# A causal convolution that reads its projection from PSUM, with the old group's share summed by GpSimd

### What does this kernel compute?

```python
def causal_conv1d(x, w, b):          # x: (B, T, D), w: (D, 4)
    T, k = x.shape[1], w.shape[1]
    xp = jnp.pad(x, ((0, 0), (k - 1, 0), (0, 0)))
    y = b
    for j in range(k):
        y = y + xp[:, j:j + T, :] * w[:, j]
    return y
q = l2norm(silu(causal_conv1d(x @ Wq, cq_w, cq_b)))   # k likewise; v without l2norm
# then, per time step: S += k (v - k S) beta;  o = q S;  norm, gate, @ Wo
```

### What does the change do?

`raw` is gone. VectorE's steps read the bank itself: the tap with lag n adds the bank's columns 0 to 256-n to the columns n to 256 of `acc`. What the old group's kept columns give to the first three columns is summed by GpSimd once per group for all six items (`sum_history`, queued before the key norms of the group before), and VectorE adds it to each item in one operation of 128x6. A bank is now released by the last convolution step and not by the tap, and the banks of `g0` and `y0` change places. `hist_summed` starts with one count for the first group, whose sum is zero.

```diff
-        bank_no = {... "x1 k1 gram0 y0", "x0 k0 v0 g0", ...}
+        bank_no = {... "x1 k1 gram0 g0", "x0 k0 v0 y0", ...}
-                emptied[f"{name}{n}"] = (tap_made, 0, 2 * (2 * t + n) + 2)
-        emptied["k0"] = (tap_made, -1, 2)
+                emptied[f"{name}{n}"] = (conv_made, 0, STEPS * (2 * t + n + 1))
+        emptied["k0"] = (conv_made, -1, STEPS)
...
 def first_tap(g, item):                                  # ScalarE
-    act.wait_ge(conv_made.sem, conv_made.after(g, 6 * (item - 1)))
-    kept = hist[:, t, 2 * half:2 * half + 2]
-    act.wait_ge(hist_moved.sem, hist_moved.after(back(g, 1), item + 1))
-    act.activation(raw[item % 2][:, :, 0:TAPS - 1], kept, ACT.Copy)
-    act.activation(raw[item % 2][:, :, TAPS - 1:TAPS - 1 + G], b, ACT.Copy)
-    act.activation(kept, b[:, :, G - (TAPS - 1):G], ACT.Copy)
+    act.wait_ge(hist_summed.sem, hist_summed.after(g, 1))
+    act.activation(hist[:, t, 2 * half:2 * half + 2], b[:, :, G - (TAPS - 1):G], ACT.Copy)
...
 def convolve(g, item):                                   # VectorE
+    dve.wait_ge(hist_summed.sem, hist_summed.after(g, 1))
+    dve.tensor_tensor(a[:, :, 0:TAPS - 1], a[:, :, 0:TAPS - 1], hist_sum[:, t, chs], ALU.add)
     for j in range(TAPS - 1):
+        lag = TAPS - 1 - j
         for m in range(2):
-            dve.scalar_tensor_tensor(a[:, m], r[:, m, j:j + G], conv_w[...j:j + 1], a[:, m], ALU.mult, ALU.add)
+            dve.scalar_tensor_tensor(a[:, m, lag:], b[:, m, 0:G - lag], conv_w[...j:j + 1], a[:, m, lag:], ALU.mult, ALU.add)
...
+def sum_history(g):                                      # GpSimd
+    pool.wait_ge(scales_ready, 3)
+    pool.wait_ge(hist_moved.sem, hist_moved.after(back(g, 1), 6))
+    pool.wait_ge(conv_made.sem, conv_made.after(back(g, 1), 6 * STEPS))
+    times_tap(total, 0).then_inc(hist_step.sem, 1)       # 128x36
+    times_tap(mid, 1).then_inc(hist_step.sem, 1)         # 128x24
+    times_tap(end, 2).then_inc(hist_step.sem, 1)         # 128x12
+    pool.wait_ge(hist_step.sem, hist_step.after(back(g, 1), 2))
+    pool.tensor_tensor(total[:, :, 0:2], total[:, :, 0:2], mid, ALU.add).then_inc(hist_step.sem, 1)
+    pool.wait_ge(hist_step.sem, hist_step.after(back(g, 1), 4))
+    pool.tensor_tensor(total[:, :, 0:1], total[:, :, 0:1], end, ALU.add).then_inc(hist_summed.sem, 1)
...
                         for n in halves:
                             make_rstd("ln1", back(g0, -1), n)
+                        sum_history(back(g0, -1))
                     key_norms(g0)
```

More of the change, by code:

```diff
@@ L113, in build @@
         beta = sb("beta", [Q4, NC])
-        raw = [sb(f"raw{p}", [2, TAPS - 1 + G]) for p in range(2)]
         acc = [sb(f"acc{p}", [2, G]) for p in range(2)]
         hist = sb("hist", [3, Q4, TAPS - 1])
+        hist_sum = sb("hist_sum", [3, Q4, TAPS - 1])
+        hist_mid = sb("hist_mid", [3, Q4, 2])
+        hist_last = sb("hist_last", [3, Q4, 1])
         kq = [sb(f"kq{p}", [2, Q4, G]) for p in range(2)]
@@ L190, in build @@
         WF = -2
+        STEPS = 1 + 2 * (TAPS - 1)
         x_loaded = signal("x_loaded", 16)
@@ L212, in build @@
         tanh_made = signal("tanh_made", 1)
-        raw_made = signal("raw_made", 6)
         tap_made = signal("tap_made", 12)
@@ L223, in build @@
         xlo_made = signal("xlo_made", 2)
-        hist_read = signal("hist_read", 6)
         hist_moved = signal("hist_moved", 6)
-        conv_made = signal("conv_made", 36)
+        conv_made = signal("conv_made", 6 * STEPS)
         scales_made = signal("scales_made", 8)
@@ L243, in build @@
         kscale_made = signal("kscale_made", 2)
+        hist_step = signal("hist_step", 4)
+        hist_summed = signal("hist_summed", 1)
         gram_masked = signal("gram_masked", Q4)
@@ L303, in plan_of @@
             return plan if body < groups else last_plan if body == groups else drain_plan
-        bank_no = {name: b for b, names in enumerate(("g1 beta gram1 gram3 y1", "x1 k1 gram0 y0", "x0 k0 v0 g0", "d0 f0 q0 v1", "d1 f1 q1 gram2"))
+        bank_no = {name: b for b, names in enumerate(("g1 beta gram1 gram3 y1", "x1 k1 gram0 g0", "x0 k0 v0 y0", "d0 f0 q0 v1", "d1 f1 q1 gram2"))
                    for name in names.split()}
@@ L402, in build @@
         filled = [(ident, 0.0), (mask_incl, 1.0), (mask_rows, 1.0), (minus_half, -0.5), (plus_half, 0.5), (minus_ident, 0.0), (ones_row, 1.0), (ones_parts, 1.0), (q_term[0], 1.0),
-                  (q_term[1], 1.0), (state[0], 0.0), (hist, 0.0), (w_stage["b"], 0.0)]
+                  (q_term[1], 1.0), (state[0], 0.0), (hist_sum, 0.0), (w_stage["b"], 0.0)]
         init_pool_steps = len(filled) + 2 + 2 * H4
@@ L699, in first_tap @@
                 act.wait_ge(proj_full.sem, proj_full.after(g, item + 1))
-                act.wait_ge(conv_made.sem, conv_made.after(g, 6 * (item - 1)))
-                kept = hist[:, t, 2 * half:2 * half + 2]
-                act.wait_ge(hist_moved.sem, hist_moved.after(back(g, 1), item + 1))
[L705 to L708, removed]
+                act.wait_ge(hist_summed.sem, hist_summed.after(g, 1))
+                act.activation(hist[:, t, 2 * half:2 * half + 2], b[:, :, G - (TAPS - 1):G], ACT.Copy).then_inc(hist_moved.sem, 1)
                 act.wait_ge(silu_made.sem, silu_made.after(g, item - 1))
@@ L716, in silu @@
                 t, half = item // 2, item % 2
-                act.wait_ge(conv_made.sem, conv_made.after(g, 6 * (item + 1)))
+                act.wait_ge(conv_made.sem, conv_made.after(g, STEPS * (item + 1)))
                 if item == 0:
@@ L1006, in convolve @@
                 t, half = item // 2, item % 2
-                r, a = raw[item % 2], acc[item % 2]
-                dve.wait_ge(raw_made.sem, raw_made.after(g, item + 1))
+                chs = slice(2 * half, 2 * half + 2)
+                b = bank[bank_no["kqv"[t] + str(half)]][:].rearrange("p (m t) -> p m t", m=2)
+                a, done = acc[item % 2], STEPS * item
                 dve.wait_ge(tap_made.sem, tap_made.after(g, 2 * item + 2))
+                dve.wait_ge(hist_summed.sem, hist_summed.after(g, 1))
+                dve.tensor_tensor(a[:, :, 0:TAPS - 1], a[:, :, 0:TAPS - 1], hist_sum[:, t, chs], ALU.add).then_inc(conv_made.sem, 1)
                 for j in range(TAPS - 1):
+                    lag = TAPS - 1 - j
                     for m in range(2):
                         if j:
-                            dve.wait_ge(conv_made.sem, conv_made.after(g, 6 * item + 2 * (j - 1) + m + 1))
-                        dve.scalar_tensor_tensor(a[:, m], r[:, m, j:j + G], conv_w[:, t, 2 * half + m, j:j + 1], a[:, m],
+                            dve.wait_ge(conv_made.sem, conv_made.after(g, done + 2 * j + m))
+                        dve.scalar_tensor_tensor(a[:, m, lag:], b[:, m, 0:G - lag], conv_w[:, t, 2 * half + m, j:j + 1], a[:, m, lag:],
                                                  ALU.mult, ALU.add).then_inc(conv_made.sem, 1)
@@ L1394, in mean_wf, with times_tap @@
                 pool.tensor_scalar(wf_sum[:], wf_sum[:], -1.0 / D, None, ALU.mult).then_inc(wf_mean_made, 1)
+            def sum_history(g):
+                taps = conv_w.rearrange("p t m j -> p (t m) j")
+                kept, total, mid, end = (t[:].rearrange("p t m j -> p (t m) j") for t in (hist, hist_sum, hist_mid, hist_last))
+                def times_tap(dst, j):
+                    n = TAPS - 1 - j
+                    return pool.tensor_tensor(dst, kept[:, :, j:], taps[:, :, j:j + 1].broadcast_to([P, 3 * Q4, n]), ALU.mult)
+                pool.wait_ge(scales_ready, 3)
[8 more added lines that the diff above has]
+                pool.tensor_tensor(total[:, :, 0:1], total[:, :, 0:1], end, ALU.add).then_inc(hist_summed.sem, 1)
             def key_norms(g):
@@ L1431, in invert_o_norm @@
                                    minus_half[:, 0:Q4 * NC // NT], ALU.pow).then_inc(o_rstd_made.sem, 1)
+            pool.sem_inc(hist_summed.sem, 1)
             for n in range(NT):
```

### What does the profiler show before the change?

How to read it: one execution, slowest core, us unless ns; L and a number is a source line. 1 busy time by engine, 2 the same in 40 slices (tenths; PEclk the granted TensorE clock), 3 DMA queues, 4 the chain that set the end, 5 groups by cost and what they waited for, 6 DMA issues and landing times.

```text
span 705.1 us, 32725 instructions; the slowest of 8 cores (698.7 to 705.1 us)
## 1 busy us (share of the span) xinstructions
PE 567.2 (80%) x14475; PEld 391.6 (56%) x14475; DVE 557.4 (79%) x1244; ACT 288.6 (41%) x763; POOL 308.4 (44%) x390
## 2 busy tenths in 40 slices
PE   1268357978699788999999899978998999479766
PEld 0145235656566675567666675666566666364323
DVE  1676995799899987999899889997999899831641
ACT  2256323443354456444543453445344642322221
POOL 4005512261868154715581458255724671621420
PEclk9989668979899799999999999999999999559887
DMA  6600100011000100002000200030001000200000
GB/s 175 216 1 2 30 2 2 4 53 44 2 4 4 63 3 4 4 3 93 4 4 4 92 4 4 3 92 4 4 3 65 4 3 4 78 19 3 31 30 31
DMA packets 10322, 21.04 MB, mean 30 GB/s; under 512 B 963, under 2 KB 963, under 8 KB 10182
## 3 DMA queue, kind: packets, MB, share of 16 engines
q1 hardware_dynamic: 10182, 18.95, 8.4%
HBM read 14.75 MB, written 4.19 MB: 27 GB/s over the span
## 4 chain that ended last, share of the span: by engine, by line
DVE 54%; PE 20%; issue 15%; ACT 6%; POOL 3%; DMA 1%; SPq 0%; POOLq 0%; DVEq 0%; ACTq 0%
DVE outer L1101 12%; DVE inv L1105 11%; DVE acc L1014 9%; PE bank L498 4%; PE bank L499 3%; PE bank L500 3%; PE bank L533 3%; DVE inv L1085 2%; PE chain_ps L545 2%; DVE inv_t L1111 2%; DVE grid_q L943 1%; DVE v_tok L1078 1%; DVE k_tok L1071 1%; DVE w_part L966 1%; DVE ssq L1050 1%
## 5 line engine op out<-in xcount | busy, mean ns | idle before, releaser
L1014 DVE SCALAR_TENSOR_TENSOR acc<-raw,params,acc 128x256 f32<-128x256 f32 x288 | 143.9, 556 | 13.0 <-ACT acc L712 12.6
L1101 DVE TENSOR_TENSOR outer<-inv 128x30 f32<-128x30 f32 (+14 forms) x240 | 88.6, 369 | 6.8
L1105 DVE TENSOR_TENSOR inv<-inv,outer 128x30 f32<-128x30 f32 (+14 forms) x240 | 87.2, 363 | 8.0
L591 PE MATMUL bank<-w_o,o_gated 128*128 128x512 f32 x128 | 65.4, 638 | 4.2 <-issue 4.2
L611 PE MATMUL bank<-w_f,late_rows 128*128 128x512 f32 x128 | 66.2, 647 | 0.0
L747 ACT ACTIVATE u_sb<-chain_ps 128x128 f32<-128x128 f32 x64 | 18.0, 281 | 116.4 <-PE chain_ps L545 116.2
L1430 POOL TENSOR_TENSOR o_rstd<-o_var,minus_half 128x16 f32<-128x16 f32 x16 | 48.6, 3046 | 26.0 <-DVE o_var L1127 26.0
L533 PE MATMUL bank<-kq 32*32 32x64 f32 x2048 | 55.8, 221 | 4.9 <-issue 4.6
L1402 POOL TENSOR_TENSOR kv_tok<-v_tok,k_norm 128x1024 f32<-128x1024 f32 x8 | 15.3, 1911 | 99.4 <-issue 99.4
L743 ACT ACTIVATE rhs<-chain_ps 128x128 f32<-128x128 f32 x64 | 18.0, 281 | 96.1 <-PE chain_ps L545 96.1
L545 PE MATMUL chain_ps<-rhs,inv_t 32*32 32x32 f32 x2048 | 31.7, 200 | 28.9 <-DVE inv_t L1116 25.9
(11 more groups left out here) (179 smaller groups left out, 1526.6 us busy)
## 6 DMA issues: line engine op xcount, KB each, us to landing
x_in<-in_x_dram SPq DMA_DIRECT2D x8, 512.0 KB, 5.1
late_rows<-in_x_dram SPq DMA_DIRECT2D x7, 512.0 KB, 5.9
out_dram<-late_rows SPq DMA_DIRECT2D x12, 256.0 KB, 2.3
late_rows<-in_L_attn_Wk_dram SPq DMA_DIRECT2D x4, 256.0 KB, 6.9
late_rows<-in_L_attn_Wq_dram SPq DMA_DIRECT2D x4, 256.0 KB, 8.7
late_rows<-in_L_attn_Wv_dram SPq DMA_DIRECT2D x4, 256.0 KB, 9.7
late_rows<-in_L_attn_Wg_dram SPq DMA_DIRECT2D x4, 256.0 KB, 10.3
z_q<-in_L_ffn_weight_dram SPq DMA_DIRECT2D x2, 512.0 KB, 7.5
```

Source lines behind the costliest of these rows:

```text
L591: last = pe.matmul(b[:], o_gated[:, kc, P * n:P * n + P], w_o[:, kc], start=(kc == 0), stop=(kc == Q4 - 1))
L1014: dve.scalar_tensor_tensor(a[:, m], r[:, m, j:j + G], conv_w[:, t, 2 * half + m, j:j + 1], a[:, m], ALU.mult, ALU.add).then_inc(conv_made. ...
L1101: dve.tensor_tensor(o, inv[:, j + 1:, j:j + 1].broadcast_to([P, n, j]), inv[:, j:j + 1, 0:j].broadcast_to([P, n, j]), ALU.mult).then_inc(s ...
L1105: dve.tensor_tensor(inv[:, j + 1:, 0:j], inv[:, j + 1:, 0:j], o, ALU.add).then_inc(s.sem, 1)
```

### How fast was the old version?

| What | Value |
| --- | --- |
| median of three runs | 708.83 us |
| profiled execution, its own time | 707.33 us |
| its span on the slowest core | 705.1 us |
| busy: TensorE / VectorE / ScalarE / GpSimd | 80% / 79% / 41% / 44% |
| a steady stretch of 6 us (357 to 363 us): TensorE / VectorE busy | 6.00 / 5.82 us |
| convolution steps on VectorE (L1014), 288 | 143.9 us, mean 556 ns |
| six of those steps from 336.49 us | 2.46 us |
| VectorE waiting for the last tap (L712) | 12.6 us in 7 waits |
| ScalarE's copies L705, L706, L708, 48 each | 9.8, 28.3 and 8.5 us |
| TensorE waiting for the inverse (L1116) | 25.9 us in 8 waits |
| VectorE, 16 columns (L940), two together | 0.25 us |
| GpSimd, one column: scale, sum or product (L1335, L1340, L1349) | 0.19 to 0.38 us |
| GpSimd's row scale (L1352) | 0.56 to 0.71 us |

### What was expected?

VectorE was taken to set the pace in the steady groups, with TensorE nearly full and taking over after about 26 us. Terms -17 - 3 + 5 + 2 + 6 = -7 us, plus perhaps 2 us from TensorE's clock, gave 700 us, range 689 to 713.

### Faster or slower?

Change in run time: -1.2%.

The changed kernel takes 701.48 us (median of 16 runs) against 709.76 us for the kernel before (16 runs); the ratio is 0.9876, 95% interval 0.9849 to 0.9903: 8.8 us less. The ratios leave out executions in which one die was slowed, three of these 16 of the changed kernel among them, so that by the medians it is 8.3 us. The profiled execution of the changed kernel took 704.14 us; its span on the slowest core was 702.3 us, where the kernel before had 705.1; the mean span of the eight cores fell from 702.2 to 697.0 us.

A forecast was written before the change was run, and what follows sets the result against it.

The forecast's parts named there:

- 17 of 22.8 us of excess in the steps: VectorE's convolution steps beside GpSimd's work: reading the projection from PSUM removes some 17 us; quiet steps stay as they were.
- ScalarE's copies: Before each of 48 items ScalarE loses 0.8 us of copies; matters only where VectorE waits for the tap: 3 us gained.
- The additions: On VectorE, 48 small additions cost about 0.1 us each, 5 us; a few with two SBUF operands held up: 2 us.
- GpSimd's queue, held until the last convolution step: Key norms start after the last step, so VectorE waits near 1 us a group before the residual addition: 6 us lost.
- A higher TensorE clock: On TensorE, shorter waits may raise the clock and gain 2 us more.
- Banks held longer: PSUM banks released by the last convolution step instead of the tap: should cost TensorE little, no figure given.

### Why the prediction came out right

**The main cause.** The convolution steps were held up where both tensor operands lay in SBUF and GpSimd worked at the same time. With the projection read from PSUM they aren't. This is shown by two kernels that differ only in that operand, ScalarE's copy of the projection being made in both: 703.01 us with the bank read, 714.49 us with the copy read, ratios 0.9927 and 1.0112 to the kernel before. Four steps beside GpSimd's division took 1.55 and 3.95 us; a step in a quiet stretch took 0.47 us in both. That the copy isn't needed any more adds about 3.6 us to the gain. Against it stands the new handling of the old group's share, about 9 us, nearly all of it because GpSimd's sums stood in its queue ahead of work that VectorE waits for. That leaves about 7 us of the measured 8.8.

The Trainium skill's page "SBUF — State Buffer", section "Who interferes with whom", says that a VectorE instruction with two SBUF inputs contends with a GpSimd instruction that reads SBUF, and one with at most one SBUF input, outside the two-port modes, does not. The traces agree for the steps: the longest took 2307 ns with two SBUF inputs and 478 ns with one. The Trainium skill's page "VectorE: DVE Perf Modes", in its section on the TRN2 errata, gives a VectorE operation a fixed 120 cycles from PSUM and 58 from SBUF; by that the quiet steps would have become slower, by an estimate of 65 ns each (62 cycles at its 0.96 GHz). They did not: the median is 473 ns from PSUM and 477 ns from SBUF, and the measurement decides.

**Step by step.** The forecast was 700 us, that is 8.8 us less; measured were 701.48 us and 8.8 us less than the kernel before. The total holds, but several of its terms were off by 2 to 6 us each, so that its closeness is luck.

- *17 of 22.8 us of excess in the steps, over their median, would go, and the time with it.* In work all of it went: the mean step is 470 ns after 556. In the time the operand's place alone is worth 11.5 us by the medians and 13 by the ratios, though VectorE has 20.5 us less work (564.7 and 544.2 us busy, means of the cores): the term was 4 to 5.5 us too large. What is missing turned into waits of VectorE, 129 us with the bank read and 116 us with the copy read, of which those for TensorE's Gram matrices are 10.9 and 5.9 us. The 11.5 us were measured with the banks held until the last step, which costs TensorE 15.6 us of waits with the copy read and 6.2 with the bank read; the operand's worth with the banks released early, as in the kernel before, wasn't measured.
- *ScalarE's copies would matter for 3 us.* With the larger of the two copies put back and read by nobody, the kernel is 0.5% slower than the changed one, about 3.6 us; the intervals allow 1 to 6.
- *The additions would cost 5 us and 2 us more where held up.* As work this was right: without the additions and the sums VectorE is busy for 7.1 us less than with the sums moved. (An addition takes 157 ns in the median, but mostly runs into the next step; its 11 us of durations are not 11 us of the engine's time.) In the time the term was too large: leaving out the whole share saves only 0.2% more than moving the sums, about 1.6 us, with nothing to 4.6 us inside the intervals. VectorE's waits grew from 116 to 120 us as its work shrank, so that part of the additions' price lay where it would have waited anyway.
- *GpSimd's queue, held until the last convolution step, would cost VectorE 1 us a group, 6 us.* The mechanism and the wait are as forecast, though its own terms, 7.8 us of GpSimd's work against 7.2 of VectorE's, give 0.6 us: VectorE stood 0.77 us in the one body read closely, and the stretch up to the residual addition grew by 1.06 us a body. The price in the time was 8 us, as the kernel with the sums queued behind the row scale shows (0.9766 against 0.9876). Only half of it is the wait itself, 3.8 us a core. Another part lies at the start of a body, which took 21.30 us where TensorE's clock fell to 1.2 GHz for a while and 19.85 us where it stayed at 2.4 GHz; with the sums moved few bodies began in that way. Why the clock stayed up there was read from the traces and not tried by itself.
- *A higher TensorE clock would add 2 us.* This step failed, and no row had stood behind it. Over the profiled run the granted clock was 0.907 after 0.913, means of the cores. After 23 of 40 body ends it was below 0.9, after 25 in the kernel before; with the sums moved this came down to 2 of 40. The clock was no gain of this change.
- *Banks held longer would cost TensorE little.* On TensorE's side this holds: its waits for the convolution came to 6.5 us a core, after none, mostly in two waits in the first bodies. Not foreseen was VectorE waiting for TensorE: its waits for the Gram matrices rose from 6.2 to 14.2 us, and the stretch from the squared keys to the transpose grew by 0.64 us a body. The held banks don't make these waits by themselves: with the copy read the banks are held as long, and VectorE waits 5.9 us there. They came with the faster steps, which bring VectorE to the Gram matrices earlier.

So the steps' relief and the row-scale wait were named rightly. The steps, the additions and the clock were priced too high and the copy and the queue's place too low. Put together by the ratios of the runs, 13 us for the steps and 3.6 for the copy against 1.6 for the additions and 8 for the queue's place make 7 us less, where 9 were forecast and 8.8 measured; some 2 us of it are not placed. The errors cancelled.

### What carries over to other kernels?

Where one VectorE instruction has a mean well above its median, look at what GpSimd does during the long ones, and read one of its two SBUF operands from PSUM if the data is there already; it may remove a copy as well. The bank is then held longer: ask who waits for it, above all where the steps are long. Work that is small in itself but waits for another engine belongs behind whatever the critical engine needs next from the same queue: here the same five sums cost 8 us in one place and about nothing a few instructions later. Price added work by what would have waited in its stretch anyway, not by the sum of its durations: these overlap, and 11 us of them were at most 7 us of work and about 2 us of time.

### What did the runs show of the hardware that was not expected?

The hold-up goes both ways: GpSimd's two divisions of 128x512 took 2.43 us beside steps with two SBUF operands and 2.05 us beside steps with one. An addition of only 6 columns with both operands in SBUF took up to 764 ns on the slowest core where GpSimd was working, against 168 ns at most, on any core, where it was idle.

One SBUF operand isn't always enough to be spared. With the steps shorter, two small operations on the squared keys came to lie beside GpSimd's next product. The one that adds a constant to 128x32 has a single tensor operand, in SBUF. First the kernel before, then the changed one:

```profile
L1040 DVE TENSOR_SCALAR ssk_eps<-ssk x8: 180/181/183, 63.8 to 562.0; 128x32 f32<-128x32 f32 x8
L1041 DVE TENSOR_SCALAR ssk_eps<-ssk x8: 181/408/410, 63.3 to 562.2; 128x32 f32<-128x32 f32 x8
```

On all cores of the changed kernel it took 403 to 413 ns in the 48 cases beside GpSimd and 180 to 182 ns in the 16 others. The second, a product of two SBUF operands (`neg_b`), went from 191 to 594 ns in the median. Together they are 3.8 us more of VectorE's time, which the shorter steps brought with them.

And the start of a body was 1.3 to 1.5 us longer where TensorE's clock left 2.4 GHz for a while than where it did not: 21.30 and 19.85 us in the changed kernel, 24.01 and 22.71 us in the kernel before. Moving five sums of GpSimd changed how often that happened from 23 to 2 of 40 ends.
